# FFN step order, finer waits and PSUM split of a fused vision-transformer kernel: six ring banks and one bank for down products

**Profile.** The page is one execution under the profiler, slowest core; times in us unless marked ns, Lnnn a source line. Parts: engine busy times, 40 slices in busy tenths (PEclk is TensorE's granted clock), DMA queues, the critical chain, the costliest instruction groups (busy, mean ns, idle before and its releaser), DMA issues.

```text
span 1533.5 us, 28384 instructions
## 1 busy us (share of the span) xinstructions
PE 1344.9 (88%) x9664; PEld 1161.4 (76%) x9664; DVE 817.6 (53%) x2380; ACT 789.9 (52%) x1640; POOL 101.6 (7%) x117
## 2 busy tenths in 40 slices
PE   6965788999899988999899988999899988999889
PEld 3662668796878878796878878796878868796889
DVE  6656636564465636565474646465564645455421
ACT  3634554646464654646454553746455553746332
POOL 7420000000000000000000000000000000000000
PEclk7988898999999999999999999999999999999889
DMA  5630000000000000000000000000000000000000
GB/s 136 142 134 2 1 12 12 2 7 13 7 13 6 2 19 12 2 6 13 8 13 6 2 19 2 12 6 13 8 12 7 2 19 1 13 6 3 16 1 11
DMA packets 25470, 27.69 MB, mean 18 GB/s; under 512 B 3537, under 2 KB 22898, under 8 KB 25173
## 3 DMA queue, kind: packets, MB, share of 16 engines
q1 hardware_dynamic: 23206, 22.64, 5.1%
q0 software_dynamic: 1568, 2.36, 0.7%
q10 hardware_dynamic: 526, 0.54, 0.1%
HBM read 18.44 MB, written 6.68 MB: 16 GB/s over the span
## 4 chain that ended last, share of the span: by engine, by line
PE 61%; DVE 15%; ACT 8%; issue 7%; DMA 1%; DVEq 0%; SPq 0%; ACTq 0%; POOL 0%; PEldq 0%
PE mlp_bank L1510 17%; PE ring L1449 5%; PE ring L1427 5%; PE ring L1492 4%; DVE mx L1161 4%; PE ring L1493 3%; PE ring L1494 3%; PE ring L1495 3%; PE ring L1496 3%; PE ring L1411 3%; PE ctx_bank L1466 3%; ACT keep_prob L947 2%; ACT L879 2%; PE ring L1370 1%; PE ring L1371 1%
## 5 line engine op out<-in xcount | busy, mean ns | idle before, releaser
L963 ACT ACTIVATE gel<-ring,keep_b 128x256 f32<-128x256 f32 x480 | 201.1, 470 | 357.9 <-PE ring L1496 357.6
L1510 PE MATMUL mlp_bank<-keep_w,gel 128*128 128x192 f32 x1920 | 356.0, 330 | 0.0
L1510 PEld LDWEIGHTS mlp_bank<-keep_w,gel 128*128 128x128 f32 x1920 | 319.6, 193 | 0.0
L1161 DVE TENSOR_REDUCE mx<-ring 128x2 f32<-128x512 f32 x384 | 241.4, 683 | 79.0 <-PE ring L1427 77.9
L1492 PE MATMUL ring<-xh,keep_w_h 128*128 128x256 f32 x480 | 161.5, 336 | 22.3 <-DVE xcl L1138 20.8
L1427 PE MATMUL ring<-kT,qT 128*128 128x256 f32 x768 | 134.4, 307 | 32.2 <-DVE mx L1161 25.3
L947 ACT ACTIVATE keep_prob<-ring 128x512 f32<-128x512 f32 x256 | 135.4, 626 | 44.3 <-PE ring L1449 42.7
L1427 PEld LDWEIGHTS ring<-kT,qT 128*128 128x128 f32 x768 | 106.2, 194 | 61.4 <-DVE mx L1161 37.1
L1493 PE MATMUL ring<-xl,keep_w_h 128*128 128x256 f32 x480 | 137.3, 286 | 0.0
L1494 PE MATMUL ring<-xh,keep_w_l 128*128 128x256 f32 x480 | 136.7, 285 | 0.0
L1449 PE MATMUL ring<-qT,kT 128*128 128x512 f32 x384 | 129.6, 437 | 7.9 <-ACT keep_prob L947 5.4
(11 more groups left out here) (242 smaller groups left out, 2160.0 us busy)
## 6 DMA issues: line engine op xcount, KB each, us to landing
h<-h_tokens SPq DMA_DIRECT2D x8, 384.0 KB, 3.3
keep_prob<-h_tokens SPq DMA_DIRECT2D x8, 384.0 KB, 3.7
out<-x SPq DMA_DIRECT2D x16, 192.0 KB, 2.0
keep_w<-in_w SPq DMA_DIRECT2D x1, 2880.0 KB, 9.8
h_tokens<-keep_hout SPq DMA_DIRECT2D x14, 192.0 KB, 2.2
raw<-in_w SPq DMA_DIRECT2D x5, 384.0 KB, 3.6
rawc<-in_w SPq DMA_DIRECT2D x10, 192.0 KB, 5.0
qT<-msT SPq DMA_DIRECT2D x64, 12.0 KB
```

The source lines that it names most:

```text
L963: ins = act.activation(gel[:, c % NGEL, q], slot(i, name)[:, q * N:(q + 1) * N], ACT.Gelu, bias=keep["b1"][:, m:m + 1])
L1161: dve.tensor_reduce(mx[:, n // HP, n % 2, n % HP // 2 * 2:n % HP // 2 * 2 + 2], slot(i, name)[:, :].rearrange("p (g n) -> p g n", g=2), AX ...
L1510: mm = pe.matmul(o[:, k * E:(k + 1) * E], gel[:, c % NGEL, q, k * P:(k + 1) * P], keep["w2"][:, e, m * E:(m + 1) * E], start=False, stop=( ...
```

**Starting point.**

| what | value |
|---|---|
| time, median of 3 runs | 1533.11 us (1532.68 to 1535.27) |
| profiled execution: its own time, its span | 1535.31 us, 1533.5 us |
| TensorE matmul busy | 1344.9 us, 88% |
| VectorE busy | 817.6 us, 53% |
| ScalarE busy | 789.9 us, 52% |
| chain that ended last: PE, DVE, ACT, issue | 61%, 15%, 8%, 7% |
| mean granted TensorE clock | 0.959 of full speed |
| one FFN tile (`up` and `down`) on TensorE at full clock | 2.47 us (tile starts at 1481.79 and 1484.26) |

**Reference program.**

```python
def ffn(x, ...):
    h = _ln(x, ln1_g, ln1_b)                       # attention of layer 1 works on h
    ...
    x = x + ctx @ out_w.T + out_b
    x = x + gelu(x @ mlp_w1 + mlp_b1) @ mlp_w2 + mlp_b2
    xm = _ln(x, ln2_g, ln2_b)
    logits = xm @ gate_w.T + gate_b
    topv, topi = jax.lax.top_k(logits, 2)
    comb = ...                                     # softmax of the two, zero elsewhere
    for e in range(4):
        he = gelu(xm @ exp_w1[e] + exp_b1[e])
        moe_out = moe_out + comb[..., e:e+1] * (he @ exp_w2[e] + exp_b2[e])
    return x + moe_out
```

**Modification.** The ring gets a sixth bank and the down products keep one. A group's first product now waits for the read of the group just before it, not of the one before that. The FFN steps are put in another order: `up`s and `down`s of the dense MLP are taken apart, the layer norm follows each sum at once, and the gate comes after tile 10. `BESIDE` places the steps anew. The first `up` after a split waits for each part of the operand where it is used. In the attention, the transposes of k and q alternate by group of heads, and each of the first three maximum pairs waits for one group of q alone.

```diff
@@ -128,7 +128,7 @@
 
     def prepare(a, b):
         return ([("qk", a, b, 0), ("qk", a, b, 1), ("v", a, b)] + [("negmax", a, 0)] * b + beside(f"heads{b}", a, 0)
-                + [(x, a, b, g) for x in "kq" for g in range(3)])
+                + [(x, a, b, g) for g in range(3) for x in "kq"])
 
     out = []
     for a in range(2):
@@ -585,12 +585,12 @@
 
 REST = 99
 BESIDE = [
-    ("start", 0, 2), ("parts", 0, 2), ("heads0", 0, 5), ("ready", 0, 3), ("max0", 0, 1), ("max0", 0, 0),
-    ("max0", 0, 3), ("max0", 0, 1), ("max0", 0, 1), ("max0", 0, 0), ("heads1", 0, 1), ("next", 0, 2),
-    ("both", 0, 2), ("mid", 0, 1), ("end", 0, 6), ("start", 1, 0), ("chain1", 1, 4), ("chain2", 1, 4),
-    ("parts", 1, 2), ("heads0", 1, 0), ("ready", 1, 1), ("max0", 1, 0), ("max0", 1, 0), ("max0", 1, 1),
-    ("max0", 1, 0), ("max0", 1, 0), ("max0", 1, 0), ("heads1", 1, 2), ("next", 1, 1), ("both", 1, 0),
-    ("mid", 1, 0), ("end", 1, 1), ("proj", 1, 2), ("over", 1, REST),
+    ("start", 0, 2), ("parts", 0, 4), ("heads0", 0, 7), ("ready", 0, 0), ("max0", 0, 0), ("max0", 0, 0),
+    ("max0", 0, 0), ("max0", 0, 0), ("max0", 0, 1), ("max0", 0, 1), ("heads1", 0, 2), ("next", 0, 10),
+    ("both", 0, 1), ("mid", 0, 1), ("end", 0, 4), ("start", 1, 0), ("chain1", 1, 4), ("chain2", 1, 1),
+    ("parts", 1, 2), ("heads0", 1, 0), ("ready", 1, 0), ("max0", 1, 0), ("max0", 1, 0), ("max0", 1, 1),
+    ("max0", 1, 0), ("max0", 1, 2), ("max0", 1, 0), ("heads1", 1, 1), ("next", 1, 0), ("both", 1, 0),
+    ("mid", 1, 1), ("end", 1, 1), ("proj", 1, 3), ("over", 1, REST),
 ]
 
 
@@ -600,16 +600,25 @@
 
 
     out = [("split", 2, 0), ("split", 2, 1)]
-    for t in range(NTILE + BEHIND):
+    for c in range(MT2):
+        out.append(("tile", c, 0 if c == BEHIND else None))
+    for d in range(1, MT2):
+        out.append(("tile", None, d))
+    out += [("sum", 0, 0), ("stats", 4, 0), ("norm", 4, 0)]
+    for c in range(MT2, ITILE):
+        out.append(("tile", c, MT2 if c == MT2 + BEHIND else None))
+    for d in range(MT2 + 1, ITILE - 1):
+        out.append(("tile", None, d))
+    out += [("split", 3, 0), ("tile", None, ITILE - 1), ("sum", 0, 1), ("stats", 4, 1), ("norm", 4, 1)]
+    for t in range(ITILE, NTILE + BEHIND):
         d = t - BEHIND
-        if t == ITILE:
-            out += [("norm", 4, 0), ("split", 3, 0)]
-        out.append(("tile", t if t < NTILE else None, d if d >= 0 else None))
-        if d >= 0 and d % MT2 == MT2 - 1:
-            g = d // MT2
-            out += [("sum", 0, g), ("stats", 4, g)] if g < PAIR else [("expert", 0, g)]
-        if t == ITILE + 2:
-            out += [("norm", 4, 1), ("split", 3, 1), ("gate", 0, 0)]
+        out.append(("tile", t if t < NTILE else None, d if d >= ITILE else None))
+        if t == ITILE + MT2:
+            out.append(("split", 3, 1))
+        if d == ITILE + BEHIND:
+            out.append(("gate", 0, 0))
+        if d >= ITILE and d % MT2 == MT2 - 1:
+            out.append(("expert", 0, d // MT2))
     return out
 
 
@@ -640,10 +649,10 @@
         sem = lambda name: ctx.enter_context(nc.semaphore(name))
         pb = lambda name: ctx.enter_context(nc.psum_tensor(name, [P, 512], F32))
 
-        NR = 5
+        NR = 6
         ring_bank = [pb(f"ring{k}") for k in range(NR)]
         ctx_bank = pb("ctx_bank")
-        mlp_bank = [pb("mlp_bank0"), pb("mlp_bank1")]
+        mlp_bank = pb("mlp_bank")
         ident = keep["ident"]
 
         h = sb("h", [P, NBLK, E])
@@ -703,7 +712,7 @@
         CHAIN = 6 + 3 * NEWTON
         PER = dict(ln_chain=CHAIN * 3 + 1, ln4_chain=12 + 6 * NEWTON, ln_affine=2, ln4_affine=2,
                    ln_out=4, ln4_out=2, y_sum=NBLK, h_beta=1,
-                   res=2, u_copy=1, hi_copy=4, fhi_copy=4, qk_hi=8, neg_hi=4, neg_done=4, pv_done=24,
+                   res=2, u_copy=1, hi_copy=4, fhi_copy=8, flo_copy=4, qk_hi=8, neg_hi=4, neg_done=4, pv_done=24,
                    pair_read=4, third_read=4, rs_done=8, 
                    down_done=NTILE, acc_read=PAIR * NMLP, gate_chain=12, gate_exp=1)
         S = {name: sem(name) for name in PER}
@@ -896,7 +905,7 @@
                 t = slice(b * N, (b + 1) * N)
                 name = ("split", s, b)
                 act.wait_ge(*full(i, name))
-                act.copy(xh[:, t], slot(i, name)[:, 0:N])
+                act.copy(xh[:, t], slot(i, name)[:, 0:N]).then_inc(S["fhi_copy"], 1)
                 act.copy(xch[0:E2, t], slot(i, name)[0:E2, N:2 * N])
                 act.copy(xch[E2:P, t], slot(i, name)[0:E2, N:2 * N]).then_inc(S["fhi_copy"], 1)
 
@@ -920,14 +929,13 @@
                 if b == 1:
                     negmax(i, a, 0)
                 beside((f"heads{b}", a, 0))
+                if isinstance(i, int) and a == 0:
+                    act.wait_ge(cleared, 2 * b + 2)
                 for g in range(3):
                     name = ("k", a, b, g)
                     act.wait_ge(*full(i, name))
                     act.copy(kT[b][:, 2 * g:2 * g + 2, :], slot(i, name)[:, :].rearrange("p (g n) -> p g n", g=2))\
                        .then_inc(read_sem(i, name), 1)
-                if isinstance(i, int) and a == 0:
-                    act.wait_ge(cleared, 2 * b + 2)
-                for g in range(3):
                     name = ("q", a, b, g)
                     act.wait_ge(*full(i, name))
                     act.copy(qT[b][64:P, 2 * g:2 * g + 2, 1, :],
@@ -1007,7 +1015,7 @@
         @block.vector
         def _(dve):
             credit(dve, "ln_chain", "ln4_chain", "ln_affine", "ln4_affine", "ln_out", "ln4_out", "h_beta", "neg_hi", "neg_done",
-                   "rs_done", "pair_read", "acc_read", "gate_chain")
+                   "rs_done", "flo_copy", "pair_read", "acc_read", "gate_chain")
 
             def statistics(after, tiles, blks=range(NBLK)):
 
@@ -1133,8 +1141,9 @@
                 xh, xl, xch, xcl = xparts[1]
                 t = slice(b * N, (b + 1) * N)
                 name, n = ("split", s, b), 2 * (s - 2) + b
-                dve.wait_ge(*at(i, "fhi_copy", n))
-                dve.tensor_tensor(xl[:, t], slot(i, name)[:, 0:N], xh[:, t].bitcast(F32), ALU.subtract)
+                dve.wait_ge(*at(i, "fhi_copy", 2 * n + 1))
+                dve.tensor_tensor(xl[:, t], slot(i, name)[:, 0:N], xh[:, t].bitcast(F32), ALU.subtract)\
+                   .then_inc(S["flo_copy"], 1)
                 dve.tensor_tensor(xcl[0:E2, t], slot(i, name)[0:E2, N:2 * N], xch[0:E2, t].bitcast(F32), ALU.subtract)\
                    .then_inc(read_sem(i, name), 1)
 
@@ -1228,7 +1237,7 @@
                                         s1[:, :].unsqueeze(2).to_broadcast([P, NBLK, NEXP]), ALU.mult))
 
             def own_bank(g):
-                return mlp_bank[g % 2][:, 0:2 * E].rearrange("p (c e) -> p c e", c=2)
+                return mlp_bank[:, 0:2 * E].rearrange("p (c e) -> p c e", c=2)
 
             def expert_sum(i, g):
 
@@ -1402,8 +1411,8 @@
                 beside((f"heads{b}", a, 0))
                 for half in range(2):
                     pe.wait_ge(*read(i, ("qk", a, b, half)))
-                for x_, src in (("k", ks), ("q", qs)):
-                    for g in range(3):
+                for g in range(3):
+                    for x_, src in (("k", ks), ("q", qs)):
                         name = (x_, a, b, g)
                         wait_room(pe, i, name)
                         for k in range(4):
@@ -1415,9 +1424,8 @@
 
             def maximum(i, a, b, m):
 
-                if m == 0:
-                    for k in range(3):
-                        pe.wait_ge(*read(i, ("q", a, b, k)))
+                if m < 3:
+                    pe.wait_ge(*read(i, ("q", a, b, m)))
                 half, g = 2 * m // HP, 2 * m % HP // 2
                 names = [("max", a, b, 2 * m), ("max", a, b, 2 * m + 1)]
                 for name in names:
@@ -1482,26 +1490,34 @@
 
                 name, (b, e, m2) = ("up", c), tile_at(c)
                 xh, xl, xch, xcl = (part[:, b * N:(b + 1) * N] for part in xparts[1])
-                if m2 == 0 and e < 2:
-                    pe.wait_ge(*read(i, ("split", 2 + e, b)))
+                n = 2 * e + b
                 wait_room(pe, i, name)
                 for q in range(2):
                     o = slot(i, name)[:, q * N:(q + 1) * N]
                     w = slice((2 * m2 + q) * P, (2 * m2 + q + 1) * P)
                     wh, wl, wc = keep["w1_h"][:, e, w], keep["w1_l"][:, e, w], keep["w1_c"][:, e, w]
+                    new = m2 == 0 and e < 2 and q == 0
+                    if new:
+                        pe.wait_ge(*at(i, "fhi_copy", 2 * n))
                     pe.matmul(o, wh, xh, start=True, stop=False)
+                    pe.matmul(o, wl, xh, start=False, stop=False)
+                    if new:
+                        pe.wait_ge(*at(i, "flo_copy", n))
                     pe.matmul(o, wh, xl, start=False, stop=False)
-                    pe.matmul(o, wl, xh, start=False, stop=False)
+                    if new:
```

(7 more changed lines are left out.)

**After the run.** The edit saved 4.6% of the run time.

The changed kernel takes 1462.41 us (median of 4 runs, 1460.07 to 1465.71) against 1533.09 us: ratio 0.9538, 95% interval 0.9513 to 0.9563. That is 71 us less. The profiled execution took 1464.52 us, its span is 1462.7 us.

The account below looks back on a forecast made before the run. TensorE, busy for 88% of the span, was taken to bound the kernel. From 1533 us, 21 us over seven turns and 5 us in the last FFN were taken off, giving 1507 us, range 1488 to 1530 us.

Parts of the forecast that it names:

- Bound by TensorE, which is idle at waits: Whole kernel: TensorE is busy for 88% of the span, no product is taken away, only its idle time can change.
- Nearly all of the 2.4 us a turn: Wait for normed rows in each double turn: some 6 us of ups and downs would cover the 5.6 us norm.
- Half of the 2.75 us a turn for the split goes: Wait for a split's low part: waiting per part, and a down between split and up, take half of 2.75 us.
- A third of the 2.9 us a turn for maxima goes: Attention's wait for maxima: the sixth bank and per-group waits for q take a third of 2.9 us a turn.
- One bank for down products costs 1.8 us a turn and 2 us at the end: Down products: 1 us a turn at the gate, 0.8 us for other groups; about 2 us in the last FFN.
- The gate's part: Logits to first expert sum: VectorE needs about 3.5 us, TensorE has about 2.5 us of work, a 1 us wait.
- the 0.8 us allowed for it: Allowance per turn for other down groups whose read VectorE, busy with maxima, delivers late.
- Net 3.0 us less waiting in each turn: Double turns: savings of 4.8 us less the single bank's waits leave 3.0 us a turn, 21 us over seven.
- The sum: Whole kernel: 1533 - 21 - 5 = 1507 us, from the seven turns and the last FFN.
- The last FFN gains 5 us: Last FFN: two waits of 6.3 us together go, its clock drops less, the gate costs about 2 us; 5 us net.
- The strongest way to no gain: Single down bank: 1 us waits at half of ten group ends, 35 us in all, about 1542 us; slower 0.12.

**Why the prediction was too small.**

The direction held, and so did the mechanism for the idle time; the size did not: 26 us were forecast and 71 us measured (1533.09 to 1462.41 us). The step that failed is that a wait of TensorE was priced by its own length alone. The forecast gave its clock nothing in the turns (a turn is one pair's attention beside the FFN of the pair before it), and 31.1 of the 70.8 us between the spans are busy time of TensorE at a higher clock. The other 39.7 us are idle time, of which 26 us were forecast.

The main cause is that the new step order with its placement lets TensorE work through the layer norm of the FFN and keeps the norm's chain from holding up VectorE's maxima, which saves both the idle time and the fall of TensorE's clock behind it. With the old order and placement put back and all else kept the kernel lost 53 of the 71 us, 34.0 us of idle and 18.2 us of busy time in its profile. But the order needs its companions: with the order and placement alone the kernel before became only 12 us faster, with no idle time saved (189.0 against 188.6 us).

- Bound by TensorE, which is idle at waits: right. It does the same 9664 matmuls, and it still is busy for 90% of the span. But its busy time was taken as fixed, and it fell by 31.1 us.
- "Nearly all of the 2.4 us a turn" for normed rows goes: right. No turn waits for them. The 5.6 us that the norm was said to take is that of the last FFN; in a turn of the kernel before it took 7.5 us for the first image, with copies of q in it, and takes 5.6 us now. The work of TensorE ahead of the transposes was said to grow from one tile of 2.5 us to some 6 us; in turn five it lasted 5.4 us before (751.48 to 756.93 us) and lasts 13.5 us now (722.19 to 735.66 us).
- Half of the 2.75 us a turn for the split goes: too little. At most 1.0 us is left. Yet the finer waits for its parts earn little by themselves: with them undone the kernel took 1467.54 us, 3 us more by the ratios and within the intervals.
- A third of the 2.9 us a turn for maxima goes, by the sixth bank and finer waits for q: only 0.3 us is left, though 1.5 us a turn of waits for ScalarE's copies came at the same products, so that the net is near the forecast. The cause was another. The 2.0 us wait in each turn of the kernel before came from VectorE being at the norm of the second image (770.05 to 774.32 us) ahead of the maxima. With six ring banks and the old order TensorE still waited 18.6 us for maxima in all; with the new order and five banks it waited 8.8 us for them at their own products and 22.4 us for a ring bank behind them. The sixth bank with the single down bank is worth 29 us in the new order.
- One bank for down products costs 1.8 us a turn and 2 us at the end: too little in the turns. Each had 2.9 us, the last FFN 2.3 us, 22.8 us in all. The gate's part was taken as 3.5 us of VectorE against 2.5 us of TensorE; measured, the first expert sum ends 3.5 us after the logits arrive (756.09 to 759.60 us) and TensorE waits 1.43 us. A second wait of 1.5 us in each turn is larger than the 0.8 us allowed for it.
- Net 3.0 us less waiting in each turn: near. It was 22.0 us over the first six turns, 3.7 us each, in part because misses of both signs met.
- The sum gave the clock nothing in the turns, and only a remark in the last FFN. This step failed most. Over the first six turns the busy time of TensorE fell by 22.5 us, as much as the idle time did. Before, the granted clock fell to 1.2 GHz twice a turn, behind waits of 2.4 and 1.4 us and behind one of 2.0 us. After, four of the seven turns show a granted clock of 1.00 throughout. That this is a cost of its own was shown by a run with useless matmuls in the waits of the kernel before: 1515.62 against 1538.1 us, 23 us faster, though nothing that it waits for came sooner. The Trainium skill, "TensorE: Matmul & The Clock Gate", in "A second HAM failure mode: psum-queue depth-cycling", reports from another kernel that short idle times between groups of matmuls made the clock swing between its two levels. The trace agrees in this: behind the wait of 2.02 us a matmul of 384 columns took 0.52 us, and elsewhere it takes 0.34 us.
- The last FFN gains 5 us: it gained 13.7 us. Its clock was 0.90 and is 0.98, and 5.2 us of the gain are busy time. Of the other 8.6 us a part was left out of the forecast: beside the 6.3 us for normed rows TensorE waited 3.3 us there for the low part of the split and 1.9 us ahead of the gate, and 0.5 us of these is left. The useless matmuls alone took 6.7 us off the last FFN.
- The first attention, which has no FFN beside it, was left out. It gained 3.6 us. Its waits for q fell from 5.0 to 1.0 us and for maxima from 4.8 to 1.8 us. The order of k and q transposes with its finer waits is worth 19 us over the kernel: with it undone TensorE waits 28.2 us for qT, since the new placement leaves no FFN step between the q transposes and the first maxima. The forecast counted it as a part of a third of 2.9 us a turn, which is 7 us in all at most.
- The strongest way to no gain, a wait of 1 us at half of the group ends: it was 15 waits in 80 groups, for the down bank to be read.

The parts differ in what they cost when put back. The old transposes and q waits cost idle time alone (25.9 us, with 1.7 us less busy time). Five ring banks and two down banks cost 12.9 us of idle and 20.3 us of busy time. These are single profiled executions and spans, so they differ by a few us from the effects by ratios.

Two things stay open. The step list and the placement were always changed together, so their shares are not known. And the same wait of 2.02 us for a maximum was followed by a fall of the clock in every turn of the kernel before, but with the useless matmuls in the other waits only in four turns of seven, for which no run here gives the reason.

**What to carry to other kernels.**

Price a wait of the matmul engine with the clock behind it: look at the granted clock of the stretch after each wait of some 2 us, and count that loss beside the idle time, as one that may come and may not. Where TensorE waits for a short piece of VectorE's work, look at what stands ahead of it in VectorE's queue: here it was a norm or a gate. A change of several parts that serve one another (order, buffers, grain of waits) is not the sum of them: put back one at a time they cost 53, 29, 19 and 3 us, while the order alone brought 12 us. A buffer is worth what the order makes of it: in the new order the sixth ring bank took away waits of 3.2 and some 2 us a turn, and the single down bank cost 2.9 us.
